# First attention on 32-row score tiles in groups of four heads, its keys and values projected inside the first feed-forward stage

## The diff under test

Keys and values of att1 are no longer projected in att1. `grouped_attention_sides` does it in ffn0, on TensorE and ScalarE, after the sum of the weights has been read and ahead of the first product. ffn0 is written anew: all eight tiles are normalised, and the first four quantised, ahead of the ternary weights; the tile loop is laid out two products ahead, with three buffers for the GELU's result.

att1 is written anew too. It works in 16 quads (one sequence, one half of the width, 16 heads). GpSimd spreads out the keys of a quad for four heads (512 columns, three buffers). The scores of a quad are four products, each over 32 rows of the array (`qT[rows]` against `kbd[rows]`), made two by two in four banks; each pair is followed by its two mask products, and is freed by one subtraction over 1024 columns. Maximum, subtraction and exponential take 1024 columns at a time. Transposes, copies and value products stay as they were, four heads at a time.

```diff
-        quantised_ffn(nc, g, a, "ffn0", g.w0, False)
-        attention(nc, g, a, Attention("att1", 8, 8, 8 ** -0.5, False), g.wa1)
+        until_att1 = ctx.enter_context(ExitStack())
+        g.kT1, g.v1 = scoped(until_att1)("kT1", [P, DC, B, P]), scoped(until_att1)("v1", [P, B, 8, 9])
+        ternary_ffn(nc, g, a, "ffn0", g.w0)
+        grouped_attention(nc, g, a, g.wa1)
+        until_att1.close()
...
+        "head_of_four": (np.arange(P)[:, None] // 8 % 4 == np.arange(4)[None, :]).astype(np.float32),
```

ffn0, TensorE and ScalarE:

```diff
                 w_pe(pe, ps_y[:, 0, 0:2])
+                turn_first(0)
+                pe.wait_ge(total_read, 1)
+                side_pe(pe, ps_h, ps_y)
                 pe.wait_ge(wq_ready, 1)
-                first_product(0, 0)
-                steps(pe, step)
+                first_product(0)
+                turn_first(1)
+                first_product(1)
+                for b in range(B + 1):
+                    if b + 2 < B:
+                        turn_first(b + 2)
+                        first_product(b + 2)
+                    if b >= 1:
+                        turn_second(b - 1)
+                        second_product(b - 1)
...
+                turn_in(0)
+                side_act(act, ps_h, ps_y)
+                turn_in(1)
+                for b in range(B + 1):
+                    if b < B:
+                        gelu(b)
+                    if b + 2 < B:
+                        turn_in(b + 2)
+                    if b >= 1:
+                        turn_out(b - 1)
```

ffn0, VectorE (before: the weights first, then for each tile the whole of normalise, maximum, quantise ahead of the GELU's maximum and quantise):

```diff
                 means_of_all(nc, g, means_ready)
+                dve.wait_ge(rstd_ready, 2)
+                for b in range(B):
+                    nc.vector.tensor_scalar(z[:, b, :], g.X[:, b, :], g.mv[:, b, 0:1], g.rstd[:, b:b + 1],
+                                            ALU.subtract, ALU.mult).then_inc(z_ready, 1)
...
+                scales_one(0)
+                for b in range(HALF):
+                    quantise_one(b)
                 w_dve(dve, ps_y[:, 0, 0:2])
...
+                scales_one(1)
...
+                for b in range(B + 2):
+                    if b < B:
+                        scale_two(b)
+                        round_two(b)
+                    if HALF <= b + 4 < B:
+                        quantise_one(b + 4)
+                    if b >= 2:
+                        finish(b - 2)
+                        count(b - 2)
```

The sides:

```diff
+    def pe_part(pe, ps_h, ps_y):
+        pe.wait_ge(w.wk.landed, 16)
+        for n in range(4):
+            half, o = n // 2, n % 2
+            for c in range(DC):
+                mm = nc.tensor.matmul(ps_h[:, n // 2, (n % 2) * 512:(n % 2 + 1) * 512], w.wk.tile[:, c, o * P:(o + 1) * P],
+                                      g.ctxT[:, c, half * HALF:(half + 1) * HALF, :].rearrange("p b s -> p (b s)"),
+                                      start=(c == 0), stop=(c == DC - 1))
+            mm.then_inc(sides_made, 1)
+        pe.wait_ge(w.wv.landed, 16)
+        for b in range(B):
+            if b >= 2:
+                pe.wait_ge(sides_read, 4 + b - 1)
+            for c in range(DC):
+                mm = nc.tensor.matmul(ps_y[:, b % 2, 0:64], g.ctxT[:, c, b, :], w.wv.tile[:, c, :],
+                                      start=(c == 0), stop=(c == DC - 1))
+            mm.then_inc(sides_made, 1)
+        pe.wait_ge(sides_read, 4 + B)
```

att1, GpSimd, TensorE, ScalarE and VectorE:

```diff
+                for q in range(U):
+                    b, c = q // 2, q % 2
+                    if q >= KB:
+                        pool.wait_ge(s_ready, 2 * (q - KB) + 2)
+                    nc.gpsimd.tensor_tensor(kbd[:, q % KB, :, :], g.kT1[:, c, b, :].unsqueeze(1).to_broadcast([P, 4, P]),
+                                            g.head_of_four[:, :].unsqueeze(2).to_broadcast([P, 4, P]), ALU.mult
+                                            ).then_inc(kbd_ready, 1)
...
+                def scores(q, n):
+                    b, c = q // 2, q % 2
+                    pair = (2 * n, 2 * n + 1)
+                    pe.wait_ge(kbd_ready, q + 1)
+                    if q == 0:
+                        pe.wait_ge(qT_ready, 4)
+                        pe.wait_ge(mask_ready, 1)
+                    else:
+                        pe.wait_ge(e_ready, 2 * q - 1 + n)
+                    if c == 0 and b:
+                        pe.wait_ge(mask_ready, b + 1)
+                    for i in pair:
+                        rows = slice(32 * i, 32 * i + 32)
+                        nc.tensor.matmul(ps_s[:, i, :], qT[rows, c, b, :],
+                                         kbd[rows, q % KB, :, :].rearrange("p r t -> p (r t)"), start=True, stop=False)
+                    for i in pair:
+                        mm = nc.tensor.matmul(ps_s[:, i, :].rearrange("p (r t) -> p r t", r=4), g.ident16[:, :],
+                                              maskneg[:, b, :].unsqueeze(1).to_broadcast([P, 4, P]),
+                                              start=False, stop=True)
                     mm.then_inc(s_ready, 1)
...
+                scores(0, 0)
+                scores(0, 1)
+                for q in range(U):
+                    b, c = q // 2, q % 2
+                    turn(q, 0)
+                    if q + 1 < U:
+                        scores(q + 1, 0)
+                    turn(q, 1)
+                    if q + 1 < U:
+                        scores(q + 1, 1)
+                    values(q, 0)
+                    if c == 0 and b:
+                        turn_o(b - 1)
+                    turn(q, 2)
+                    values(q, 1)
+                    turn(q, 3)
+                    values(q, 2)
+                    if c == 0 and b:
+                        output(b - 1)
+                    values(q, 3)
...
+                for q in range(U):
+                    pt_copy(q, 0)
+                    pt_copy(q, 1)
+                    if q + 1 < U:
+                        exponent(q + 1, 0)
+                    if q % 2 == 0 and q:
+                        act.wait_ge(o_turned, q // 2)
+                        nc.scalar.copy(oT[:, :, :].rearrange("p c t -> p (c t)"), ps_m[:, 0:D]).then_inc(oT_ready, 1)
+                    pt_copy(q, 2)
+                    pt_copy(q, 3)
+                    if q + 1 < U:
+                        exponent(q + 1, 1)
...
+                def shift(q):
+                    k = q % 2
+                    for n in range(2):
+                        heads, banks = slice(8 * n, 8 * n + 8), slice(2 * n, 2 * n + 2)
+                        source = ps_s[:, banks, :].rearrange("p i (r t) -> p (i r) t", r=4)
+                        dve.wait_ge(s_ready, 2 * q + n + 1)
+                        nc.vector.tensor_reduce(top[:, k, heads], source, AX.X, ALU.max).then_inc(top_ready, 1)
+                        dve.wait_ge(top_ready, 2 * q + n + 1)
+                        if q >= 2:
+                            dve.wait_ge(pt_turned, 4 * (q - 2) + 2 * n + 2)
+                        nc.vector.tensor_tensor(e[:, k, heads, :], source,
+                                                top[:, k, heads].unsqueeze(2).to_broadcast([P, 8, P]), ALU.subtract
+                                                ).then_inc(e_ready, 1)
```

More of the change, by code:

```diff
@@ L458, in ternary_weights, with ternary_ffn @@
     return act_part, pe_part, pool_part, dve_part, wq_ready, unit, mean
-def quantised_ffn(nc, g, a, name, w, rms_norm):
+def ternary_ffn(nc, g, a, name, w):
     with Stage(nc, name) as st:
[L468 to L485, removed]
@@ new lines, in ternary_ffn @@
+        means_ready, rstd_ready = st.sem("means"), st.sem("rstd")
+        (z_ready, scale1_ready, q1_ready, q1_turned, q1T_ready, h_ready, gelu_ready, lim2_ready,
+         scale2_ready, shifted_ready, q2_ready, q2_turned, q2T_ready, y_ready, x_done, stats_done, factors,
+         max2_ready, out2_ready) = (
+            st.sem(n) for n in (
+                "z_ready", "scale1_ready", "q1_ready", "q1_turned", "q1T_ready", "h_ready", "gelu_ready", "lim2_ready",
+                "scale2_ready", "shifted_ready", "q2_ready", "q2_turned", "q2T_ready", "y_ready", "x_done",
+                "stats_done", "factors", "max2_ready", "out2_ready"))
@@ new lines, in ternary_ffn @@
+        sem_a, total_read = st.sem("chain_a"), st.sem("total_read")
+        HALF = B // 2
+        z, t1 = st.sb("z", [P, B, D]), st.sb("t1", [P, D])
+        q1, q1T = st.sb("q1", [P, HALF, D], BF16), st.sb("q1T", [P, 2, DC, P], BF16)
+        max1, lim1, inv1, out1 = (st.sb(n, [P, B]) for n in ("max1", "lim1", "inv1", "out1"))
+        h, shifted = st.sb("h", [P, 3, FF]), st.sb("shifted", [P, FF])
+        q2, q2T = st.sb("q2", [P, 2, FF], BF16), st.sb("q2T", [P, 2, FC, P], BF16)
+        max2, lim2, inv2, out2 = (st.sb(n, [P, B]) for n in ("max2", "lim2", "inv2", "out2"))
@@ L492, in quantised_ffn @@
         wq[0].flat, wq[1].flat = w1q[:, :, :].rearrange("p c f -> p (c f)"), w2q[:, :, :].rearrange("p c f -> p (c f)")
[L493 to L503, removed]
```

(229 more changed lines are left out.)

523 lines of the change are left out of this document (117 added, 406 removed).

## The program it belongs to

```python
x = x + conv(layernorm(x), ...)
x = x + _L0_ffn_ref(layernorm(x), w1, w2)              # "ffn0": 1024 wide inside
x = x + _L1_xattn_ref(layernorm(x), ctx, causal, padding, Wq, bq, Wk, bk, Wv, bv, Wo, bo)   # "att1"
x = x + _L1_ffn_ref(...)                               # "ffn1"
...                                                    # int8 attention "att2", mixture, cosine attention, mixture

def _L0_ffn_ref(x, w1, w2):
    def _bitlinear(x, w):
        rms = rsqrt(maximum(mean(w * w), EPS))
        w_quant = clip(round(w * rms), -1.0, 1.0) / rms
        scale = 127.0 / maximum(max(abs(x), axis=-1), EPS)
        x_quant = clip(round(x * scale), -128.0, 127.0) / scale
        return einsum('bsd,fd->bsf', x_quant, w_quant)
    return _bitlinear(gelu(_bitlinear(x, w1), approximate=False), w2)

def _L1_xattn_ref(X, encoder_output, causal_mask, padding_mask, Wq, bq, Wk, bk, Wv, bv, Wo, bo):
    HID, H, G = (256, 32, 8)                           # 32 query heads of 8, 8 groups share a key and value head
    q = X @ Wq.T + bq
    k = encoder_output @ Wk.T + bk
    v = encoder_output @ Wv.T + bv
    scores = einsum('bgrqd,bgkd->bgrqk', q, k) / sqrt(8)
    scores = where(causal_mask | padding_mask, -inf, scores)
    out = einsum('bgrqk,bgkd->bgrqd', softmax(scores), v)
    return out @ Wo.T + bo
```

## Baseline

| | |
|---|---|
| median of 3 runs | 1148.18 us (1147.51 to 1151.37) |
| profiled execution, its own time | 1150.65 us |
| its span | 1148.9 us |
| mean granted TensorE clock | 0.805 |
| busy, share of the span: PE, PEld | 68%, 45% |
| DVE, ACT, POOL | 47%, 27%, 30% |

### One profiled run, no edit

One profiled execution on the slowest core, in us unless ns is written; L12 is line 12 of the kernel. 1 busy time (PEld: TensorE's weight loads), 2 busy tenths in 40 slices (PEclk: granted clock), 3 DMA queues, 4 the chain that ended last, 5 costly groups with the idle time before them and its releaser, 6 DMA issues. The chain is left out here.

```text
span 1148.9 us, 12755 instructions
## 1 busy us (share of the span) xinstructions
PE 779.4 (68%) x4267; PEld 514.7 (45%) x4268; DVE 545.6 (47%) x1152; ACT 311.6 (27%) x516; POOL 348.7 (30%) x327
## 2 busy tenths in 40 slices
PE   4964586999998454798799899995397620387000
PEld 2421244766775233687656455553254310276000
DVE  4878943556556686689251111115435650022332
ACT  2012433444445343355222122221164300011000
POOL 3940005523404453434116200004100057300771
PEclk9975888999998756599579999997689765599555
DMA  9800000000000000000095111112000511295364
GB/s 330 294 16 1 0 0 1 1 1 0 0 1 1 0 1 1 18 2 1 6 389 198 30 46 37 46 33 68 19 2 12 168 61 38 49 282 171 94 96 66
DMA packets 55457, 74.07 MB, mean 64 GB/s; under 512 B 7356, under 2 KB 46343, under 8 KB 55410
## 3 DMA queue, kind: packets, MB, share of 16 engines
q1 hardware_dynamic: 44722, 55.59, 14.7%
q0 software_dynamic: 6144, 13.54, 5.4%
q10 hardware_dynamic: 4544, 4.33, 1.2%
HBM read 54.80 MB, written 21.89 MB: 67 GB/s over the span
## 5 line engine op out<-in xcount | busy, mean ns | idle before, releaser
L2279 PE MATMUL moe_ps_gu<-arena,moe_rowsT 128*128 x184 | 86.7, 615 | 5.8 <-issue 5.0
L1216 PE MATMUL att_ps_s<-att_kbd,att_q_slot 128*128 128x512 f32 x128 | 72.2, 647 | 13.5 <-POOL att_kbd L1116 9.0
L2500 POOL DMA_INDIRECT moe_gate_up<-moe_y_slots,moe_slot x48 | 46.4, 967 | 88.0 <-DMA moe_y_slots<-moe_y 73.7
L2380 DVE TENSOR_TENSOR moe_h<-moe_silu,moe_ps_gu 128x512 f32<-128x512 f32 x23 | 15.8, 688 | 115.3 <-ACT moe_silu L2346 115.3
L1426 DVE TENSOR_REDUCE att_top<-att_ps_s 128x4 f32<-128x512 f32 x64 | 43.9, 686 | 41.1 <-PE att_ps_s L1220 40.2
L2491 POOL DMA_INDIRECT moe_z_slots<-moe_Z,moe_slot x48 | 46.9, 976 | 52.6 <-DVE moe_slot L1982 38.2
L1238 PEld LDWEIGHTS att_ps_o<-att_v,att_pt 128*128 128x128 f32 x512 | 62.2, 192 | 0.9
L2203 POOL DMA_INDIRECT moe_Z<-moe_y_slots,moe_slot x16 | 15.3, 956 | 154.8 <-DMA moe_y_slots<-moe_y 149.2
L1238 PE MATMUL att_ps_o<-att_v,att_pt 128*128 (+1 forms) x512 | 62.0, 249 | 0.0
L120 POOL TENSOR_SCALAR var<-mv 128x8 f32<-128x8 f32 x8 | 2.0, 246 | 196.7 <-DVE mv L128 196.7
L1116 POOL TENSOR_TENSOR att_kbd<-att_k_slot,L_head_mask 128x2048 f32<-128x2048 f32 x16 | 57.4, 3609 | 0.6
(11 more groups left out here) (390 smaller groups left out, 1784.3 us busy)
## 6 DMA issues: line engine op xcount, KB each, us to landing
arena<-in_L_gate_up_dram SPq DMA_DIRECT2D x8, 1024.0 KB, 14.4
moe_gate_up<-in_L_gate_up_dram SPq DMA_DIRECT2D x16, 512.0 KB, 5.9
moe_z_slots<-zeros SPq DMA_DIRECT2D x11, 512.0 KB, 10.8
arena<-in_L_down_dram SPq DMA_DIRECT2D x8, 512.0 KB, 12.8
moe_down<-in_L_down_dram SPq DMA_DIRECT2D x8, 512.0 KB, 8.5
moe_rows<-moe_z_slots SPq DMA_DIRECT2D x8, 384.0 KB, 8.2
moe_y_slots<-moe_y ACTq DMA_DIRECT2D x8, 384.0 KB, 7.0
moe_rows<-moe_z_slots SPq DMA_DIRECT2D x23, 128.0 KB, 2.1
```

Of the source, the lines that this page charges most:

```text
L1216: mm = nc.tensor.matmul(ps_s[:, u % 2, :], q_slot[:, k, c, :], kbd[:, k, c, h0:h0 + 4, :].rearrange("p r t -> p (r t)"), start=True, stop= ...
L2279: mm = nc.tensor.matmul(ps_gu[:, k, which, :], rowsT[:, k, c, :], gate_up_at(e, c, which), start=(c == 0), stop=(c == DC - 1))
L2500: pool.indirect_dma_start(got[:, b % GATHERS, k, :], None, slots.y, bass.IndirectOffsetOnAxis(slot[:, k, b:b + 1], 0),).then_inc(gathered[ ...
```

## A guess before measuring

The prediction took TensorE to bound the att1 loop, at the full granted clock. From 1148.2 us it took 22 for the loop and 12 ahead of it, with 0 for ffn0: 1114 us, range 1102 to 1130.

## Measured

Run time went up by 6.5%.

The changed kernel takes 1223.49 us (median of 4 runs, 1221.73 to 1232.65), the kernel before 1149.78 us beside it (median of 4): a ratio of 1.065, 95% interval 1.059 to 1.070. It is slower by 74 us.

A forecast was written before the change was run, and what follows sets the result against it.

The forecast's parts named there:

- The loop is bound by TensorE and stays so.: att1 loop: TensorE, busy 39.1 of 40 us, stays the bound, as every new wait ends before TensorE needs it.
- Two 32-row products overlap.: att1 score products: a pair costs about 1.1 to 1.3 us instead of 2.04, 0.7 us saved for each of 32.
- The loop saves 22 us and takes about 9.2 us a quad (16 heads of one sequence).: att1 loop of 172 us: only score products shorten, saving 22 us; about 9.2 us a quad instead of 10.7.
- The strongest way to a slower kernel is a lower clock.: att1 score loop: new waits thin TensorE's work, clock falls to 0.8, 147 us grow by 37, about 1151; slower: chance 0.03.
- Ahead of the loop att1 saves 12 us and ffn0, into which the projections of keys and values moved, nothing.: Before att1's loop: 31.1 us become about 19, saving 12; ffn0 booked at 0, give or take 4 us.

## Afterwards

### Why the prediction was wrong

The main cause of the outcome: score products that use 32 rows of TensorE's array, two at a time, leave the granted clock at 1.2 GHz through the whole att1 loop. The loop takes 268.6 us instead of 172. With the same products over 64 rows, the added rows of the queries holding zeros, the loop took 153.2 us and the kernel 1112.51, against 1223.49 as changed and about 1150 before: using 32 rows instead of 64 costs 111 us. The kernel before, with its score products cut to 32 rows and nothing else, took 1307.58 us against 1145.12.

Point by point:

- *The loop is bound by TensorE and stays so.* Right. It is busy for 40.00 of 40 us in the changed loop, and VectorE for 15.15. The wide maximum, subtraction and exponential end in time, and they do so near the full clock too: with 64 rows TensorE was busy for 150.8 us of the loop's 153.2, at 0.94.
- *Two 32-row products overlap.* Right. A pair takes 2.08 us at 1.2 GHz; with 64 rows a pair took 1.13 at 2.4 GHz, and over all 128 rows, where nothing overlaps, 1.88. So the overlap is worth 0.75 us a pair at the full clock, where 0.7 was booked. The Trainium skill, "TensorE: Matmul & The Clock Gate", in the section "Part 3: Packing small matmuls — row/col tiling", says that products in different row groups run at the same time; the trace agrees, with 2.08 us for both where one after the other would take about 4.1.
- *The loop saves 22 us and takes about 9.2 us a quad (16 heads of one sequence).* This is the step that failed. It took durations at the full clock, which the loop before had, and kept that clock without a reason for it. At 0.50 a quad took 16.8 us and the loop lost 96.6. With the clock back the durations were nearly right: with 64-row products (zeros in the added query rows) and a clock of 0.94 the loop took 153.2 us, 9.6 a quad and 19 less than before. The sum was also uneven in itself: 22 us off 172 leave 150, or 9.4 a quad, and not 9.2 and 147.
- *The strongest way to a slower kernel is a lower clock.* The right quantity by the wrong road, and too mild. The prediction had waits thin the engine's work and the clock fall to 0.8, for 1151 us. There was no thinning: TensorE was busy for 255 of 255 us, from 170 to 425 us, at 0.50. The same page of the Trainium skill, in "Part 1: The HAM clock gate (the "warmup" mystery)", has the clock follow how busy TensorE has been of late, and calls it warm after sustained work. By that rule alone this loop would have warmed up, and the kernel would have come near the 1112.51 us that it took with 64 rows. The trace differs, and the trace decides: in this loop being busy by the profile was not enough, and the rows of the array in use made the difference.
- *Ahead of the loop att1 saves 12 us and ffn0, into which the projections of keys and values moved, nothing.* Better than said. From att1's first statistics to the first scores it took 31.3 us before (150.8 to 182.1) and 17.7 after (145.9 to 163.6), 13.6 less; and the stretch up to there ended 4.9 us earlier, though its first product came 6.6 us later. Together 18.5 us. The rewritten tile loop (normalising and half of the quantising left out, products issued two tiles ahead) gave back more than the projections cost; no run tells its parts from one another.

Four other causes of a clock of 0.50 are ruled out by runs. The cold start: the loop before also starts at 0.50 and is at 1.00 within 8 us. The order and the waits: the changed kernel with nothing but its score products over all 128 rows had 0.88 over the loop and took 1136.73 us (its scores come out as other numbers; so do those over 64 rows of real queries, 1108.09 us, and those of the kernel before over 32 rows). The shorter streaming: with 64 rows the overlap and the columns were the same and the clock was 0.96, and in the kernel before, 32-row products that stream as long as ever lowered it from 1.00 to 0.50. The values: with zeros in the added rows of the queries every product had the value that it has in the changed kernel, and the clock was 0.96 as with numbers in them.

What stays open: how rows, overlap, order and the share of other work weigh against each other. The mask products issued twice gave 0.87 in one stretch of 40 us and 0.50 in the next, 0.61 over the loop, and 1205.54 us. Products over all 128 rows had 0.88 in the new order and 0.98 in the old one, and in the new order 64 rows had more, 0.94. It may be the rows in use at the same time that matter, and not those of one product: the second attention has 32-row products too, but four at once, and in the kernel before it was granted 1.00 from 500 to 540 us, though TensorE was busy for only 35.9 of the 40:

```profile
467.00:490.00 23.00, 20.53 (x112) 17.58 (x116) 16.29 (x23) 8.81 (x15) 9.04 (x6) 0.50 0.00 1
500.00:540.00 40.00, 35.92 (x328) 32.52 (x320) 38.33 (x77) 21.92 (x40) 17.10 (x12) 1.00 0.01 2
```

Its mix of other work differs (the score products take 4.7 of the 40 us there, against 62.3 of 255 in the changed att1 loop) and it too starts at 0.50, so this is a hint and not shown. Four score products at once were not tried in att1, and neither were zeros in the streamed keys.

### What to carry to other kernels

Before a product is cut to fewer rows of the array, ask what the granted clock is in that stage and what share of TensorE's work the cut products are: a bound engine that loses half its clock pays on every instruction, here also on transposes and value products that no line of the change touched. If two small products are to overlap, give each half of the array and fill the added rows of the loaded operand with zeros; here that cost four more activations ahead of the loop and turned 6.5% slower into 3.3% faster. In the profile, look at the granted clock beside the busy share: a stage that reads 100% busy at 0.50 is a different finding from one at 1.00.

### What the runs showed of the hardware

- TensorE can be busy without a gap for some 255 us and be granted 0.50 all the while.
- Two products that overlap take the same time with 32 rows each as with 64 (2.08 us a pair at 0.50), but the clock differs: 0.50 with 32 rows, 0.96 with 64 in the same kernel.
- Products over 32 rows do not exclude the full clock everywhere: where four of them run at once, in the second attention, 1.00 was granted for 40 us.
- Added rows whose loaded operand is zero go with the high clock as others do: 1112.51 us with zeros in the queries, 1108.09 (one run) with values in them.
- With 64 rows the clock is not steady. It fell to 0.50 now and then within the loop (a pair took 2.08 us there instead of 1.13), which is why windows of 40 us read 0.96:

```profile
188.34 1.09 PE L1089 MATMUL att_ps_t<-ident,att_e 128*128 128x128 f32 x4
189.36 2.08 PE L1075 MATMUL att_ps_s<-att_kbd,att_qT 64*128 64x512 f32 x4
191.37 0.65 PE L1078 MATMUL att_ps_s<-att_maskneg,ident 128*128 128x512 bf16 x2
191.86 0.60 PE L1089 MATMUL att_ps_t<-ident,att_e 128*128 128x128 f32 x4
```

These rows are from the kernel with 64 rows of real queries: the score pair at 189.36 us runs at half the clock, the transposes at 191.86 at the full one again.
